# First layer of a two-layer gated linear attention: attend placed directly ahead of the scores, scores in 128x32 tiles

### What does this kernel compute?

```python
q = x @ Wq * Dk ** (-0.5); k = x @ Wk; v = x @ Wv
gk = log_sigmoid(x @ Wg1 @ Wg2) / 32.0
...
gc = cumsum(gk)                       # inside a chunk
q_i = q * exp(gc)
k_i = k * exp(-gc)
A = einsum('ncthd,ncshd->nchts', q_i, k_i)     # scores
A = where(mask, A, 0.0)
o_intra = einsum('nchts,ncshd->ncthd', A, v)   # attend
...                                   # a scan adds what earlier chunks hand on
o = o / sqrt(mean(o * o) + EPS) * gn
r = x @ Wr
return (o * (r * sigmoid(r))) @ Wo
```

### What was edited?

Scores of the first layer are made by four matmuls of 32 keys each for every 128 tokens, instead of two of 64. Attend of half (g-1, x) moves from behind `project_gv(b)` to directly ahead of `scores0(g, x)`, so behind `project_qk(a)`, `sum_gate(a)` and, in their groups, the heads and the norm sums. The data and the work of the other engines stay.

```diff
                 for j in range(TILES):
-                    for w in range(2):
-                        line = 2 * j + w
-                        a = nc.tensor.matmul(pA[w * WIN:(w + 1) * WIN, x, j * H * OWN:(j + 1) * H * OWN],
-                                             ki[kh % NK][:, line * WIN:(line + 1) * WIN],
+                    for part in range(P // OWN):
+                        line = 2 * j + part * OWN // WIN
+                        a = nc.tensor.matmul(pA[part * OWN:(part + 1) * OWN, x, j * H * OWN:(j + 1) * H * OWN],
+                                             ki[kh % NK][:, j * P + part * OWN:j * P + (part + 1) * OWN],
                                              Qbd[g % 2][:, :, x * (S // 2) + line * OWN:x * (S // 2) + (line + 1) * OWN],
                                              start=True, stop=True)
...
                     if b < KH0:
                         project_gv(b)
-                    if g > 0:
-                        attend0(g - 1, x)
                     if a < KH0:
                         project_qk(a)
                         sum_gate(a, (a - 1) // 2)
...
                     if g == PG + 2 and x == 1:
                         pe.wait_ge(y_ready, 1)
+                    if g > 0:
+                        attend0(g - 1, x)
                     scores0(g, x)
```

### What does the profiler show before the change?

How to read it: one execution, slowest core, us unless ns; L and a number is a source line. 1 busy time by engine, 2 the same in 40 slices (tenths; PEclk the granted TensorE clock), 3 DMA queues, 4 the chain that set the end, 5 groups by cost and what they waited for, 6 DMA issues and landing times.

```text
span 198.8 us, 5541 instructions; the slowest of 8 cores (194.1 to 198.8 us)
## 1 busy us (share of the span) xinstructions
PE 169.0 (85%) x2116; PEld 115.6 (58%) x2116; DVE 159.3 (80%) x272; ACT 134.7 (68%) x257; POOL 50.8 (26%) x49
## 2 busy tenths in 40 slices
PE   2796588798898999999999788889799999999941
PEld 2463365576676666665566367666566666664611
DVE  3748956899898989898987664578888988987995
ACT  2259558796979797879465846646669769766760
POOL 8400022222242424242402100020222422421330
PEclk9999979999999999999999969999999999999995
DMA  6800214531414141411110001100010010000101
GB/s 128 251 22 14 38 32 78 109 107 31 77 27 75 33 71 38 74 38 31 30 29 1 3 8 23 48 20 23 7 26 18 13 30 0 3 2 3 53 16 40
DMA packets 21594, 8.32 MB, mean 42 GB/s; under 512 B 17280, under 2 KB 20448, under 8 KB 21568
## 3 DMA queue, kind: packets, MB, share of 16 engines
q1 hardware_dynamic: 20976, 7.27, 16.2%
q0 software_dynamic: 176, 0.35, 0.8%
q10 hardware_dynamic: 416, 0.35, 0.7%
HBM read 2.52 MB, written 0.52 MB: 15 GB/s over the span
## 4 chain that ended last, share of the span: by engine, by line
PE 46%; DVE 25%; issue 15%; ACT 10%; DMA 1%; DVEq 1%; ACTq 0%
PE pAO L1069 8%; PE pAO L1085 4%; ACT gln L436 4%; DVE AT L730 3%; PE pAO L1102 3%; DVE ki L722 3%; DVE gcap L680 3%; PE pGV L986 3%; DVE Z L791 2%; PE pQK L992 2%; PE pAO L1119 2%; PE pGV L987 2%; PE pQK L993 2%; PE pAO L1039 2%; PE pC L1025 2%
## 5 line engine op out<-in xcount | busy, mean ns | idle before, releaser
L352 POOL TENSOR_TENSOR gate_lo<-gate,gate_hi 128x512 f16<-128x512 f32 x22 | 26.4, 1198 | 106.5 <-DVE gate_hi L694 106.5
L986 PE MATMUL pGV<-Whi,F 128*128 128x256 f16 x96 | 23.2, 280 | 5.9 <-DVE gate L687 3.1
L360 POOL TENSOR_TENSOR og<-o_r,fac 128x512 f32<-128x512 f32 x14 | 18.4, 1313 | 34.6 <-issue 17.6
L687 DVE SCALAR_TENSOR_TENSOR gate<-pGV,gln 128x512 f32<-128x512 f32 x24 | 16.6, 691 | 11.8 <-ACT gln L436 11.3
L987 PE MATMUL pGV<-Wlo,F 128*128 128x256 f16 x96 | 23.1, 280 | 0.0
L736 DVE TENSOR_TENSOR AT<-pAO,CONST 128x1024 f32<-128x1024 f32 x16 | 19.5, 1217 | 0.5 <-PE pAO L1069 0.5
L730 DVE TENSOR_TENSOR AT<-pAO,CONST 128x1024 f32<-128x1024 f32 x16 | 19.5, 1216 | 0.5 <-PE pAO L1039 0.3
L425 ACT ACTIVATE gexp<-pGV 128x512 f32<-128x512 f32 x24 | 14.4, 598 | 7.5 <-PE pGV L987 7.5
L1069 PEld LDWEIGHTS pAO<-QI,ki 32*128 32x128 f32 x256 | 15.5, 186 | 6.6 <-issue 5.4
L436 ACT ACTIVATE gln<-gcap 128x512 f32<-128x512 f32 x24 | 15.2, 633 | 5.9 <-DVE gcap L680 5.8
L1069 PE MATMUL pAO<-QI,ki 32*128 32x128 f32 x256 | 18.6, 283 | 0.2 <-issue 0.2
(11 more groups left out here) (135 smaller groups left out, 379.0 us busy)
## 6 DMA issues: line engine op xcount, KB each, us to landing
Qbd<-QI SPq DMA_DIRECT2D x64, 32.0 KB, 1.9
X<-in_x SPq DMA_DIRECT2D x4, 260.0 KB, 6.1
F<-U0hi SPq DMA_DIRECT2D x14, 64.0 KB, 2.4
F<-U0lo SPq DMA_DIRECT2D x14, 64.0 KB, 2.5
XRES<-in_xres SPq DMA_DIRECT2D x1, 512.0 KB, 4.0
F<-U1hi SPq DMA_DIRECT2D x14, 32.0 KB, 1.9
F<-U1lo SPq DMA_DIRECT2D x14, 32.0 KB, 1.9
Wraw<-in_proj ACTq DMA_DIRECT2D x1, 256.0 KB, 7.2
```

Source lines behind the costliest of these rows:

```text
L352: nc.gpsimd.tensor_tensor(gate_lo[kh % 2][:], gate[kh % 2][:], gate_hi[kh % 2][:], ALU.subtract).then_inc(gate_lo_ready, 1)
L360: nc.gpsimd.tensor_tensor(og[:, g % PG, :], o_r[g % 2][:], fac[:], ALU.mult).then_inc(og_ready, 1)
L986: nc.tensor.matmul(o, tok, Whi[n][:, 0:2, :].rearrange("p a n -> p (a n)"), start=True, stop=False)
```

### What were the times without the change?

| what | before |
|---|---|
| median of 3 runs | 201.97 us (201.08 to 204.04) |
| profiled execution | 200.6 us, span of its slowest core 198.8 us |
| spans of the 8 cores | 194.1 to 198.8 us |
| granted TensorE clock, mean of a core | 0.956 to 0.981 |
| TensorE matmul busy | 169.0 us (85%), 2116 instructions |
| VectorE busy | 159.3 us (80%) |
| ScalarE busy | 134.7 us (68%) |
| GpSimd busy | 50.8 us (26%) |
| chain that ended last, by engine | TensorE 46%, VectorE 25%, issue 15%, ScalarE 10% |

### What was predicted before the run?

The prediction took VectorE and ScalarE to bound the first layer's middle groups, with TensorE slack. Delays of 1.25, 1.0 and 1.6 us sum to 3.85; waits swallow about a third, leaving 2.5: 204.5 us, range 201.3 to 207.0.

### Faster or slower?

The edit cost 1.1% of the run time.

The changed kernel takes 204.31 us, median of 20 runs, against 202.05 us for the kernel before in 20 runs: a ratio of 1.0112, 95% interval 1.008 to 1.0145. It is slower by about 1.1%. Ratios here compare fast runs with fast runs alone, while a median is taken over all runs, so a ratio need not be the quotient of the two medians beside it.

A forecast was written before the change was run, and what follows sets the result against it.

The forecast's parts named there:

- The change acts through the end of attend: In each second half, the later end of attend releases ScalarE's square and then VectorE's o_r, both in mid program order.
- Middle groups: Second halves of about five middle groups: square near 68.85, o_r near 69.5 instead of 69.23, 0.25 us later, 1.25 us together.
- Seventh group: Gate sums 0.58 us earlier, then 0.7 us of attend; square at about 100.1 instead of 99.11, 1.0 us later.
- Eighth group: Attend falls behind the head, which ends at 107.30; o_r near 108.6 instead of 106.97, 1.6 us later.
- Waits at the layer's end: At the first layer's end, waits should swallow about a third of the 3.85 us sum, so 2.5 us remain.
- Fewer tile switches: On TensorE, removed tile-size switches save a tenth or two of a microsecond per half, mostly off the path.
- The other side: Tile switches cost the path 0.3 us in each of some 14 halves, the later square finds slack: about 199.5 us.

### Why was the prediction right in its outcome, and where its steps missed?

The main cause: attend, the product of masked scores and values, now stands later in TensorE's order, so at the end of the first layer it finishes late in the second halves of the last two of eight groups, and ScalarE's square, VectorE's product o_r and with them the layer's last store wait for it. The stretch from the second mask of the sixth group to that store grew from 25.14 to 27.00 us, 1.86 of the 2.01 us that the layer lost. With attend put back in the last two groups alone, the stretch took 24.89 us and the kernel 0.997 of the time before (interval 0.992 to 1.002); with narrow tiles and attend everywhere in its old place it took 0.9935 (0.990 to 0.997); the move without the narrow tiles took 27.14 us there.

The forecast was 204.5 us, plus 2.5; measured were 204.31 us, a ratio of 1.0112. Its steps, one by one:

- *The change acts through the end of attend, which releases the square and then o_r.* This held. VectorE waits 6.5 us before o_r instead of 2.8, and ScalarE 16.5 us before the square instead of 10.3.
- *Middle groups: o_r 0.25 us late in each of five groups, 1.25 us in all.* This is the step that failed. The square did start 0.8 us later and o_r 0.2 us, as forecast, but the first six groups together lost only 0.15 us. The forecast followed the delay to o_r and stopped there. The instruction behind o_r on VectorE, the gate, was waiting for the gate's logarithm anyway: it started 0.77 us after o_r before and 0.61 us after. On ScalarE, too, the square's new wait stands where the logarithm had waited; the idle time ahead of the logarithm fell from 5.9 to 1.7 us.
- *Seventh group: gate sums 0.58 us earlier, then attend, the square 1.0 us late.* The size was off a little: measured from the sixth group's second mask, the sums start 0.26 us earlier, because ahead of them TensorE now waits 0.62 us for ScalarE to copy r out of the bank, a wait that attend had mostly covered. The square came 1.25 us late (101.26 less 92.52, against 99.11 less 91.62). Put back in that half alone, attend gave back 1.11 us of the stretch.
- *Eighth group: attend falls behind the head, the output projection that waits for the gated output; o_r 1.6 us late.* With that half alone changed in the kernel before, o_r came 1.47 us late (108.50 less 91.68 is 16.82 us after the mask, against 107.59 less 92.24, 15.35 us); the layer's end was 1.01 us late. Part of the rest is swallowed at the mask behind o_r, which before had waited for scores that stood behind the head: it came 1.19 us late (109.61 less 91.68, against 108.98 less 92.24). In the changed kernel, where the seventh group is late already, o_r came 2.30 us late in all (110.17 less 92.52, against 106.97 less 91.62), so the eighth group added 1.05 us to the 1.25.
- *Waits at the layer's end swallow about a third of the sum.* The forecast took 1.35 us off its sum of 3.85. Of the 2.30 us by which o_r was late, 0.44 us were swallowed and 1.86 us remained. That the total came close is luck: what was taken off too much is about what the middle groups never lost.
- *Fewer tile switches lie mostly off the path.* In the first six groups this held: with the narrow tiles alone they took 55.02 us, against 55.01. Not at the layer's end: there the narrow tiles alone shortened the stretch by 0.44 us, and the kernel to 0.9935. Scores start 0.47 us after attend where both have 32 columns (101.00 less 100.53), and 0.58 us after it where the scores have 64 (98.88 less 98.30). The Trainium skill, TensorEngine Tiling (Array Packing), section "Key Properties", says that a change of tiling mode, not merely of the tile, drains TensorE; these 0.11 us agree with it, though no run here isolates the drain itself.
- *The other side: switches that cost the path 0.3 us in each of some 14 halves, about 199.5 us.* These terms make 4.2 us, which would be 197.8 us and not 199.5. The runs showed a tenth of that in the stretches, 0.43 us in all with the narrow tiles alone.

### What carries over to other kernels?

When a matmul group moves within its engine's order, follow the first instruction that its end releases, and then the one behind that in its own engine's order: if that one waits for something else, the delay ends there. A steady loop may hide such a delay in every turn while the last turns, where the pipeline runs dry, pay for it in full. Before two changes are judged together, run each alone: here the narrow tiles gained and the move lost, and with them a move that spares the last two groups cost nothing that the time shows (ratio 0.997, interval 0.992 to 1.002).

### What did the runs show of the hardware that was not expected?

In the profiled execution of the changed kernel the layer's end took 27.00 us on four cores and 27.53 on three. The granted clock of two of them, windows view, columns busy time and count of TensorE, its weight loads, VectorE, ScalarE, GpSimd, then the clock; core 0 first, core 1 second:

```profile
116.00:118.00 2.00, 1.75 (x42) 1.02 (x30) 1.92 (x5) 0.76 (x2) 0.00 (x0) 1.00 0.00 0
118.00:120.00 2.00, 1.92 (x14) 1.57 (x14) 1.07 (x4) 1.16 (x4) 0.00 (x0) 1.00 0.10 16
...
116.00:118.00 2.00, 1.75 (x31) 1.24 (x26) 1.40 (x4) 0.49 (x1) 0.00 (x0) 0.63 0.00 0
118.00:120.00 2.00, 2.00 (x9) 1.77 (x10) 0.64 (x3) 0.96 (x3) 0.00 (x0) 0.52 0.15 22
```

Core 0 kept the full 2.4 GHz there; core 1 fell to 0.52, near the 1.2 GHz level, and was 0.53 us longer in the stretch. From 112 to 116 us both had TensorE busy for nearly the same time, 2.25 and 2.24 us of 4, at the full clock. The kernel before has such a core too: 0.50 from 116 to 118 us on its slowest, and 25.75 us in the stretch against 25.14, so the change did not bring it. What decides between the cores is not shown by these runs.
